# First layer's feed-forward: the silu product kept in PSUM, maximum and scaling read from there, the rounding constant taken from the magnitude, gate banks in a ring

### What does this kernel compute?

```python
def fp4_quant_dequant(x):
    xb = x.reshape(shape[:-1] + (shape[-1] // BLOCK, BLOCK))        # BLOCK = 16
    scale = jnp.max(jnp.abs(xb), axis=-1, keepdims=True) / 6.0
    scale = jnp.maximum(scale, jnp.float32(1e-12))
    xn = xb / scale
    idx = jnp.searchsorted(_MID, jnp.abs(xn))
    q = _GRID[idx] * jnp.sign(xn) * scale                           # grid 0 .5 1 1.5 2 3 4 6
    return q.reshape(shape)

gate = fp4_linear(x, w_gate)      # x: 2048 x 128, w_gate, w_up: 352 x 128
y = fp4_linear(x, w_up)
h = jax.nn.silu(gate) * y         # 2048 x 352
return fp4_linear(h, w_down)      # quantizes h in blocks of 16, 352 -> 128
```

### Which lines change?

The product of silu and up is written back into the up bank in PSUM; the maximum (per tile) and the scaling (per tile) read it there, so `hid` is gone. The exponent-bits step on VectorE is replaced by an absolute value on ScalarE (`Abs`) and one VectorE step, max with 1.5 and times 2^22 - 1. Banks 0 and 1 are a ring for gates, input transposes and weight transposes; banks 2 to 5 hold up for four tiles; the transposed values and the output columns share banks 6 and 7. On VectorE a unit's maximum and scaling now stand ahead of the next unit's product. On TensorE `down(u - 2)` stands ahead of `gate_up(u + 2)` and `turn(u - 1)`, where it stood behind both. The weight transposes and the cast that feeds them stand one unit earlier. The computed values are meant to be those of before.

```diff
         with Phase(nc, "l0f") as ph:
             UT = 2
             NU, UW, SETS = TILES // UT, UT * P, 3
-            nh = UT * FF0 // Q16
-            small = [[ph.sb(f"h{n}{i}", [P, nh]) for n in ("am", "sc", "in")] for i in range(SETS)]
-            wide_ = [[ph.sb(f"h{n}{i}", [P, nh, Q16]) for n in ("a", "c")] for i in range(SETS)]
-            th = lambda u: [v[:, :] for v in small[u % SETS]] + [v[:, :, :] for v in wide_[u % SETS]]
+            NQ = FF0 // Q16
+            amax, scale, inv = ([ph.sb(f"{n}{i}", [P, UT, NQ]) for i in range(SETS)] for n in ("am", "sc", "in"))
+            ha, hc_ = ([ph.sb(f"{n}{i}", [P, UT, NQ, Q16]) for i in range(SETS)] for n in ("ha", "hc"))
             xqT = DT[:, 0, :]
-            sg = [ph.sb(f"sg{i}", [P, FF0]) for i in range(UT)]
-            hid = [ph.sb(f"hid{i}", [P, UT, FF0]) for i in range(2)]
+            sg = [ph.sb(f"sg{i}", [P, FF0]) for i in range(2 * UT)]
             hqT = [ph.sb(f"hqT{i}", [P, FT0, UW]) for i in range(2)]
-            (x_turned, xqT_ready, gu_done, silu_done, hid_done, h_steps, h_scaled, h_round, hq_ready, h_turned, hqT_ready, out_done,
-             out_ready) = (
-                ph.sem(n) for n in ("x_turned", "xqT_ready", "gu_done", "silu_done", "hid_done", "h_steps", "h_scaled", "h_round", "hq_ready",
-                                    "h_turned", "hqT_ready", "out_done", "out_ready"))
-            BG, BT, BX, BO = S.bank[0:4], S.bank[4:6], S.bank[6], S.bank[7]
-            weights = FfnWeights(nc, S, W, FFN_LAYERS, ph, [BX])
-            W_AT = {5: (0,), 6: (1,), 7: (2,), 8: (3, 4), 9: (5,)}
+            (x_turned, xqT_ready, gate_done, up_done, freed, hid_done, amax_ready, scale_ready, inv_ready, a_ready, abs_done, c_ready, round_steps,
+             hq_ready, h_turned, hqT_ready, out_done, out_ready) = (
+                ph.sem(n) for n in ("x_turned", "xqT_ready", "gate_done", "up_done", "freed", "hid_done", "amax_ready", "scale_ready", "inv_ready",
+                                    "a_ready", "abs_done", "c_ready", "round_steps", "hq_ready", "h_turned", "hqT_ready", "out_done", "out_ready"))
+            W_AT = {4: (0,), 5: (1,), 6: (2,), 7: (3, 4), 8: (5,)}
+            uses = []
+            for u in range(-2, NU + 1):
+                if u + 2 < NU:
+                    if (u + 2) * UT % TPB == 0:
+                        uses.append(("x", (u + 2) * UT // TPB))
+                    uses += [("g", (u + 2) * UT + k) for k in range(UT)]
+                uses += [("w", n) for n in W_AT.get(u, ())]
+            use = {what: m for m, what in enumerate(uses)}
+            ring_bank = lambda what: S.bank[use[what] % 2]
+            up_bank = lambda t: S.bank[2 + t % 4]
+            blocks = lambda m: m.rearrange("p (n q) -> p n q", q=Q16)
+            bank_ab, bank_co = S.bank[6], S.bank[7]
+            out_cols = bank_co[:, UW:2 * UW]
+            weights = FfnWeights(nc, S, W, FFN_LAYERS, ph, [ring_bank(("w", n)) for n in range(6)])
             unit = lambda u: slice(u * UW, (u + 1) * UW)
-            bt = lambda f: BT[f // 2][:, (f % 2) * UW:(f % 2 + 1) * UW]
             with ph.block() as block:
                 @block.sync
@@ -893,79 +903,112 @@
                 @block.vector
                 def _(dve):
                     def hidden(u):
-                        if u >= 2:
-                            dve.wait_ge(h_scaled, u - 1)
                         for k in range(UT):
                             t = u * UT + k
-                            dve.wait_ge(silu_done, t + 1)
-                            dve.wait_ge(gu_done, t + 1)
-                            nc.vector.tensor_tensor(hid[u % 2][:, k, :], BG[2 * (t % 2) + 1][:, 0:FF0], sg[k][:, :], ALU.mult).then_inc(hid_done, 1)
+                            dve.wait_ge(freed, use["g", t] + 1)
+                            dve.wait_ge(up_done, t + 1)
+                            nc.vector.tensor_tensor(up_bank(t)[:, 0:FF0], up_bank(t)[:, 0:FF0], sg[t % 4][:, :], ALU.mult).then_inc(hid_done, 1)
+                    def scales(u):
+                        i = u % SETS
+                        for k in range(UT):
+                            t = u * UT + k
+                            dve.wait_ge(hid_done, t + 1)
+                            nc.vector.tensor_reduce(amax[i][:, k, :], blocks(up_bank(t)[:, 0:FF0]), AX.X, ALU.max, apply_absolute_value=True).then_inc(amax_ready, 1)
+                        dve.wait_ge(amax_ready, (u + 1) * UT)
+                        if u >= SETS:
+                            dve.wait_ge(hq_ready, u - SETS + 1)
+                        nc.vector.tensor_scalar(scale[i][:, :, :], amax[i][:, :, :], 1.0 / 6.0, 1e-12, ALU.mult, ALU.max).then_inc(scale_ready, 1)
+                        dve.wait_ge(scale_ready, u + 1)
+                        nc.vector.reciprocal(inv[i][:, :, :], scale[i][:, :, :]).then_inc(inv_ready, 1)
+                        dve.wait_ge(inv_ready, u + 1)
+                        if u >= SETS:
+                            dve.wait_ge(h_turned, u - SETS + 1)
+                        for k in range(UT):
+                            t = u * UT + k
+                            nc.vector.scalar_tensor_tensor(ha[i][:, k, :, :], blocks(up_bank(t)[:, 0:FF0]), FP4_NUDGE,
+                                                           inv[i][:, k, :].unsqueeze(2).broadcast_to([P, NQ, Q16]), ALU.mult, ALU.mult).then_inc(a_ready, 1)
+                    def spacing(u):
+                        i = u % SETS
+                        dve.wait_ge(abs_done, u + 1)
+                        nc.vector.tensor_scalar(hc_[i][:, :, :, :], hc_[i][:, :, :, :], 1.5, FP4_SPACING, ALU.max, ALU.mult).then_inc(c_ready, 1)
                     hidden(0)
                     for u in range(NU):
+                        scales(u)
                         if u + 1 < NU:
                             hidden(u + 1)
-                        if u >= SETS:
-                            dve.wait_ge(h_turned, u - SETS + 1)
-                        dve.wait_ge(hid_done, (u + 1) * UT)
-                        fp4_scale(nc, dve, hid[u % 2][:, :, :].rearrange("p k (n q) -> p (k n) q", q=Q16), th(u), h_steps, h_scaled, u)
+                        spacing(u)
                 @block.gpsimd
                 def _(pool):
                     for u in range(NU):
-                        pool.wait_ge(h_scaled, u + 1)
-                        fp4_round(nc, pool, th(u), h_round, hq_ready, u)
+                        i = u % SETS
+                        a, c = ha[i][:, :, :, :], hc_[i][:, :, :, :]
+                        pool.wait_ge(c_ready, u + 1)
+                        nc.gpsimd.tensor_tensor(a, a, c, ALU.add).then_inc(round_steps, 1)
+                        pool.wait_ge(round_steps, 2 * u + 1)
+                        nc.gpsimd.tensor_tensor(a, a, c, ALU.subtract).then_inc(round_steps, 1)
+                        pool.wait_ge(round_steps, 2 * u + 2)
+                        nc.gpsimd.tensor_tensor(a, a, scale[i][:, :, :].unsqueeze(3).broadcast_to([P, UT, NQ, Q16]), ALU.mult).then_inc(hq_ready, 1)
                 @block.tensor
                 def _(pe):
+                    def ring_free(what):
+                        if use[what] >= 2:
+                            pe.wait_ge(freed, use[what] - 1)
                     def gate_up(u):
                         b = u * UT // TPB
                         if u * UT % TPB == 0:
-                            if b:
-                                pe.wait_ge(xqT_ready, b)
+                            ring_free(("x", b))
                             for k in range(TPB):
-                                last = nc.tensor.transpose(BX[:, bass.ts(k, P)], S.TMPT[:, b * TPB + k, :], S.ident[:, :])
+                                last = nc.tensor.transpose(ring_bank(("x", b))[:, bass.ts(k, P)], S.TMPT[:, b * TPB + k, :], S.ident[:, :])
                             last.then_inc(x_turned, 1)
-                        pe.wait_ge(xqT_ready, b + 1)
+                            pe.wait_ge(xqT_ready, b + 1)
                         for t in range(u * UT, (u + 1) * UT):
-                            if t >= 2:
-                                pe.wait_ge(hid_done, t - 1)
-                            for i in range(2):
-                                last = nc.tensor.matmul(BG[2 * (t % 2) + i][:, 0:FF0], xqT[:, bass.ts(t, P)], wgT[:, i, :], start=True, stop=True)
-                            last.then_inc(gu_done, 1)
+                            ring_free(("g", t))
+                            nc.tensor.matmul(ring_bank(("g", t))[:, 0:FF0], xqT[:, bass.ts(t, P)], wgT[:, 0, :], start=True, stop=True).then_inc(gate_done, 1)
+                            if t >= 4:
+                                pe.wait_ge(a_ready, t - 3)
+                            nc.tensor.matmul(up_bank(t)[:, 0:FF0], xqT[:, bass.ts(t, P)], wgT[:, 1, :], start=True, stop=True).then_inc(up_done, 1)
                     def turn(u):
                         pe.wait_ge(hq_ready, u + 1)
```

(62 more changed lines are left out.)

### Where does the old version spend its time?

The page is one execution under the profiler, slowest core; times in us unless marked ns, Lnnn a source line. Parts: engine busy times, 40 slices in busy tenths (PEclk is TensorE's granted clock), DMA queues, the critical chain, the costliest instruction groups (busy, mean ns, idle before and its releaser), DMA issues. The chain is left out here.

```text
span 704.0 us, 9324 instructions
## 1 busy us (share of the span) xinstructions
PE 602.5 (86%) x3108; PEld 400.1 (57%) x3108; DVE 463.1 (66%) x816; ACT 385.3 (55%) x798; POOL 371.5 (53%) x290
## 2 busy tenths in 40 slices
PE   5999888799898997886398668897999989898877
PEld 2433445355454544655366646896889867555546
DVE  6797699899898975974454497642325655365533
ACT  3589799789798843332369943322212346323340
POOL 0687598889999952765610181967305710112220
PEclk9999698999999999889799998999999999999999
DMA  4053143446567402000240012415112100000002
GB/s 117 4 119 58 30 121 85 110 116 125 122 124 139 110 0 68 0 0 1 80 126 1 1 17 31 131 49 164 26 38 70 32 1 1 0 1 0 1 0 61
DMA packets 45673, 40.14 MB, mean 57 GB/s; under 512 B 12167, under 2 KB 32569, under 8 KB 45626
## 3 DMA queue, kind: packets, MB, share of 16 engines
q1 hardware_dynamic: 44602, 37.45, 22.7%
q0 software_dynamic: 1024, 2.10, 1.0%
HBM read 33.44 MB, written 6.09 MB: 56 GB/s over the span
## 5 line engine op out<-in xcount | busy, mean ns | idle before, releaser
L407 PE MATMUL bank<-l0s_ring,all_ident 128*128 128x512 f32 x256 | 121.6, 608 | 2.6 <-POOL l0s_ring L661 2.6
L792 DVE TENSOR_TENSOR_SCAN l0s_ring<-l_XM,l0s_carry,bank 128x512 f32<-128x512 f32 x62 | 74.6, 1255 | 8.1 <-PE bank L390 7.3
L661 POOL TENSOR_TENSOR l0s_ring<-l0s_ring,l0s_c_rest 128x1024 f32<-128x1024 f32 x32 | 68.0, 2141 | 15.1 <-DVE l0s_ring L792 10.7
L407 PEld LDWEIGHTS bank<-l0s_ring,all_ident 128*128 128x128 f32 x256 | 46.4, 195 | 49.0 <-issue 41.2
L548 ACT ACTIVATE all_XNT<-l_wraw,l_wins 128x256 f32<-128x256 f32 x160 | 67.7, 494 | 9.6 <-PE bank L390 9.5
L661 POOL TENSOR_TENSOR l0s_ring<-l0s_ring,all_XF 128x1024 f32<-128x1024 f32 x31 | 64.2, 2086 | 8.0 <-DVE l0s_ring L792 7.3
L390 PEld LDWEIGHTS bank<-all_ident,all_XNT 128*128 128x128 f32 x320 | 38.2, 144 | 30.9 <-issue 18.6
L527 ACT ACTIVATE l_XM<-l_DT,l_negA 128x512 f32<-128x512 f32 x80 | 52.7, 709 | 0.0
L390 PE MATMUL bank<-all_ident,all_XNT 128*128 128x128 f32 x320 | 44.0, 279 | 6.8 <-ACT all_XNT L548 4.9
L792 DVE TENSOR_TENSOR_SCAN l0s_ring<-bank,l0s_carry,l0s_ring 128x512 f32<-128x512 f32 x34 | 41.8, 1261 | 1.8 <-POOL l0s_ring L651 1.8
L651 POOL TENSOR_TENSOR l0s_ring<-l_DTU,l0s_b_all 128x1024 f32<-128x1024 f32 x19 | 38.1, 2004 | 0.0
(11 more groups left out here) (421 smaller groups left out, 1503.0 us busy)
## 6 DMA issues: line engine op xcount, KB each, us to landing
l0s_c_rest<-bc_rows SPq DMA_DIRECT2D x16, 512.0 KB, 5.4
all_XF<-bc_rows SPq DMA_DIRECT2D x16, 512.0 KB, 5.3
l0s_b_all<-bc_rows SPq DMA_DIRECT2D x19, 256.0 KB, 6.2
l_wall<-in_L_ffn_W SPq DMA_DIRECT2D x14, 256.0 KB, 4.6
all_X<-in_L_attn_x SPq DMA_DIRECT2D x4, 256.0 KB, 3.6
gx<-l1m_TD SPq DMA_DIRECT2D x1, 1024.0 KB, 5.2
gy<-l1m_TD SPq DMA_DIRECT2D x1, 1024.0 KB, 8.6
out<-all_X SPq DMA_DIRECT2D x4, 256.0 KB, 2.3
```

Source lines behind the costliest of these rows:

```text
L407: last = nc.tensor.matmul(bank_y[j][:, :], S.ident[:, :], hc[n % CRING][:, j, :], start=False, stop=(n % DS == DS - 1))
L661: nc.gpsimd.tensor_tensor(hc[n % CRING][:, :, :], h[n % RING][:, :, :], wide(c_wide[p % HRING][:, n % 2, :]), ALU.mult).then_inc(hc_ready, 1)
L792: nc.vector.tensor_tensor_scan(h[n % RING][:, j, :], factor, added, before, ALU.mult, ALU.add).then_inc(h_ready, 1)
```

### How long did it take before?

| what | us |
|---|---|
| time, median of 3 runs | 702.89 (701.53 to 705.58) |
| time of the profiled execution | 705.77 |
| its span in the profile | 704.0 |
| first transpose of the stage's inputs starts | 264.0 |
| first `fp4_round` on GpSimd starts | 276.73 |
| starts of the later seven | 283.20, 289.66, 296.51, 302.99, 311.38, 318.22, 324.65 |
| last instruction of the stage ends | 337.97 |
| GpSimd L135, L137, L139 within the stage, mean of one | 1.68, 1.68, 1.65 |
| VectorE L902 (product, 128x352, out of PSUM), mean | 0.52 |
| VectorE L122 (maximum, 128x704), mean | 0.88 |
| VectorE L125 (scaling, 128x704), shortest, median, longest | 0.89, 1.73, 1.95 |
| VectorE L126 (exponent bits), shortest, median, longest | 0.53, 1.06, 1.60 |
| TensorE L934, eight passes (gate and up of a unit) | 2.53, or 5.06 at half clock |
| mean granted TensorE clock over the span | 0.944 |

### What happened to the run time?

Run time went down by 1.5%.

The changed kernel takes 691.87 us (median of 6 runs, 691.55 to 696.48) against 702.89 before (median of 6 runs as well): a ratio of 0.9849, interval 0.9821 to 0.9876, so about 11 us less. The profiled execution after has a span of 689.9 us (its own time 691.66).

What follows compares the result with a forecast made beforehand. GpSimd's rounding was taken to pace the stage before, TensorE after the change while gates are made. The stage ends near 329 us, 9 less; half-clock gate groups take back 2; net about 7 less: 696 us, range 689 to 702.5.

Steps and rivals of the forecast that it cites:

- The main cause: VectorE beside GpSimd: SBUF-to-SBUF steps stretch when GpSimd is busy; the change takes the scaling's stretched source out of SBUF.
- A pace of 5.4 us a unit for GpSimd: GpSimd's rounding: with one SBUF-to-SBUF VectorE step left per unit, about 5.4 us a unit instead of 6.85.
- The first rounding 2.4 us earlier: Start of the stage: GpSimd's first rounding about 2.4 us earlier, as unit 0 is scaled ahead of unit 1's product.
- TensorE paces while gates are made: TensorE's order with its round trip: 7.0 us a unit, plus about 1.2 per input block; 5 us only behind the last gate.
- the clock's term: TensorE's gates: one or two groups at half clock, 5.06 instead of 2.53 us, take back 2 us.
- The other way that the forecast named: TensorE-ScalarE round trip delays absolute values, three more half-clock gate groups: stage ends 5 us later, 708 us; chance of slower 0.09.
- The exponent step moved to ScalarE: VectorE's exponent step becomes ScalarE's absolute value, about 0.8 us; counted with the scaling towards GpSimd's 5.4 us a unit.
- The time from the last rounding to the next layer: Stretch behind GpSimd's last rounding: no size of its own, only within the stage's end near 329 us, 9 less.

### Why was the prediction right, and where it missed?

The forecast was 696 us, 7 less; measured are 691.87, 11 less. The direction and the main cause hold, the size was too small: the forecast had the stage end at 329 us and 2 us later for the clock, so at 331, and it ends at 326.2. Below, the stage is the first layer's feed-forward, a unit is two of its sixteen tiles of 128 rows, and rounding is GpSimd's work on a unit.

**The main cause.** VectorE's scaling of the feed-forward's hidden values had both of its tensor operands in SBUF, as GpSimd's rounding has, and its lengths and ends in the trace are those of a step that passes only between two GpSimd instructions. After the change it reads the product from PSUM. With the product alone put back into SBUF the kernel took 701.6 us, a ratio to the kernel before of 0.9966 where the change has 0.9849, and with the product in SBUF but the small reciprocal in PSUM the time from first to last rounding was 42.42 us, equal to the changed kernel's 42.41, where it was 50.75 with both in SBUF. Two more kernels, both with the exponent mask on VectorE, differ in the product's place alone: with it in PSUM the ratio was 0.9851 and the stage 63.1 us, with it in SBUF 0.9958 and 72.7. One scaling step of 128x352 takes 0.52 us with one operand in PSUM and 1.60 us (median) with both in SBUF. The forecast named this: steps from SBUF to SBUF stretch beside GpSimd, and the change takes one away.

The Trainium skill, SBUF — State Buffer, section "Who interferes with whom", says that a VectorE instruction with two SBUF inputs contends with a GpSimd instruction that reads SBUF, and that one with at most one SBUF input outside the two-port modes does not. The traces agree: 1.60 against 0.52 us for the scaling, and in the run with the product in SBUF the maximum, which reads it as its one input, took 0.51 us a tile beside a busy GpSimd.

**A pace of 5.4 us a unit for GpSimd, once only one stretched step is left.** Measured: 5.35 us in four of seven intervals. The pace was right, though two steps stay stretched and not one: the rounding constant (1.25 us where it takes 0.53 beside an idle GpSimd) and the step of 44 columns that makes the scale (0.89 us in place of 0.19).

**The first rounding 2.4 us earlier, since unit 0 is scaled ahead of unit 1's product.** Measured: 2.5. It comes with the order alone: with the product in SBUF and the exponent mask on VectorE again, but the new order kept, the part before the first rounding was still 2.1 us shorter than before.

**TensorE paces while gates are made, and nothing is given back there.** This step failed. Of the 4.8 us by which the stage's end was put too late, 2 are the clock's term below; the rest lies in this step and in the stretch behind the last rounding, which the forecast did not give apart. TensorE's cycle was sized a little high: 7.0 us and 8.2 with an input block were forecast, 6.41 and 7.79 are the distances between the output sums. But the gates of the first four units are all made by 279.1 us, when GpSimd has just finished its first unit, so it has work in store, and three of its intervals that lie in this time are 5.35 us. With one product of 1.13 us a unit left out of TensorE's work, only two intervals got clearly shorter (7.44 to 5.73 and 6.41 to 5.53). The third long one, 7.14 us, is ScalarE's: a cast of 2.12 us stands ahead of the absolute value. With the cast and the weight transposes one unit later this interval was 5.35 us and the next one 8.20.

**Two microseconds taken back by gate groups (the gate and up products of a unit) at half clock.** Also missed: behind the first unit there are none. The granted clock over the stage is 0.97, where it was 0.86; TensorE's idle times directly ahead of its gates are 1.6 us and less, where one was 3.3 before. Whether these shorter idle times are the reason was not tested, and one of the two half-clock groups of before had only 0.9 us of idle time directly ahead of it. The other way that the forecast named, units of 7.5 us or more and three more gate groups at half clock, did not come: a unit takes 6.06 us on average.

**The exponent step moved to ScalarE.** The forecast counted it as a gain together with the scaling. With the mask put back on VectorE alone the ratio to the kernel before was 0.9851 (0.9805 to 0.9897), that of the whole change 0.9849. In most units the mask costs GpSimd 0.16 us; the absolute value costs 1.6 us in the interval behind the cast and 1.0 us in a later one, where it stands behind copies in ScalarE's queue.

**The time from the last rounding to the next layer** was part of the forecast's end of the stage, but not named as a term. It is 3.64 us shorter, and with the new order alone, without the PSUM product and ScalarE's absolute value, still 3.4 shorter. In the changed kernel the last output sum starts 1.83 us after the last transposes of rounded values, where it was 5.06: the sum of the unit before no longer stands between. With the weight transposes alone put back one unit later, 0.5 us of the 3.64 were lost.

Together: of 11.7 us in the stage, 2.55 lie before the first rounding, 5.5 between first and last, 3.64 behind. The order of the work alone, with the banks and the ring, gives 2.6 us for the stage, and about 3 us of the time; the rest needs the scaling to have an operand in PSUM. With product and mask in their old places the new order even lengthens the middle by 2.9 us, to 7.37 us a unit: the next unit's product stands between the mask and the constant that GpSimd waits for. In the last unit, which has no product there, the interval was 6.61 us.

### What carries over to other kernels?

Where VectorE and GpSimd work side by side, look at the shortest and the median length of each VectorE step. Here one whose two tensor operands both lay in SBUF ran only between GpSimd's instructions, and one operand in PSUM, even a small broadcast one, freed it. Steps with one tensor operand can wait as well: the mask and the constant, from SBUF to SBUF, did, the maximum did not. Cut in two, such a step waits for two gaps (3.21 us in place of 1.78), so look at what stands behind it: a mask behind the two pieces no longer had to wait. Between the last VectorE step that GpSimd waits for and the steps it follows from, put no work of the next unit, unless another engine is busy with this unit meanwhile. A step moved to an engine with time to spare still stands in that engine's queue; ask what long instruction lies ahead of it.

### What did the runs show that was not expected?

- A step that contends costs by where it falls, not by its length. The mask of 128x704 took 1.59 us beside GpSimd before the change, and 0.61 us in the run that had only the mask back, as it started 0.2 us before the border between two GpSimd instructions.
- Even a step of 44 columns waits. The scale's own step (L921, 128x44, SBUF to SBUF) took 0.19 us in unit 0, with GpSimd idle, and 0.89 us beside a busy one, ending where GpSimd's instruction ended. The Trainium skill, SBUF — State Buffer, section "Who interferes with whom", names this kind of step (`tensor_scalar`) among those that can contend with GpSimd for the shared ports; the trace agrees, 0.89 against 0.19 us.
- The first gates of the stage ran in part at half clock in some executions and at full clock in others, with nearly the same instructions ahead of them: 8.6 us to the first rounding in two of the profiles, 10.2 to 10.7 in the others with the new order. That is at least 1.6 us which belongs to no edit.
